# Softplus summed in PSUM by TensorE, and one GpSimd multiply per state, in a selective-scan kernel

### What is the reference?

```python
delta = jax.nn.softplus(dt_r @ W_delta + b_delta)      # dt: 768 channels x 9216 positions
def step(h, inps):
    u_t, dt, B_t, C_t = inps
    dA = jnp.exp(dt[:, :, None] * A)                   # the decay, 16 states for each channel
    h = dA * h + (dt * u_t)[:, :, None] * B_t[:, None, :]
    y = jnp.einsum('bdn,bn->bd', h, C_t) + Dv * u_t
    return (h, y)
```

### What does the change do?

The weights of delta are halved, so that the bank holds delta/2. ScalarE makes |delta/2| and exp(-2|delta/2|), takes the logarithm of one plus that directly, and makes -1 - exp as well. VectorE makes only the rounding error of that sum, from SBUF to SBUF. TensorE adds |delta/2|, the logarithm and the rounding error to the bank with three multiplications by the identity, and ScalarE copies the finished dt from the bank to SBUF, between two decays. GpSimd multiplies all six tiles of a state in one instruction, and the rings of dt*u*B and h have three places instead of two. The steps in which softplus tiles are worked on move a little.

```diff
-DELTA_AT = {2 * k: k for k in range(KT)}
+DELTA_AT = {0: 0, 2: 1, 4: 2, 7: 3, 9: 4, 11: 5}
...
+H_RING, DBU_RING = 3, 3
...
-                b = bb[:, pair % 2, n % 2, :].unsqueeze(1).broadcast_to([128, HALF, T])
-                for half in range(2):
-                    ks = slice(half * HALF, (half + 1) * HALF)
-                    pool.wait_ge(du_ready, KT * c + (half + 1) * HALF)
-
-                    wait(pool, scanned, KT * (g - 2) + (half + 1) * HALF)
-                    pool.tensor_tensor(dbu[:, g % 2, ks, :], du[:, c % 2, ks, :], b, ALU.mult).then_inc(dBu_ready, 1)
+                b = bb[:, pair % 2, n % 2, :].unsqueeze(1).broadcast_to([128, KT, T])
+                pool.wait_ge(du_ready, KT * (c + 1))
+
+                wait(pool, scanned, KT * (g - DBU_RING + 1))
+                pool.tensor_tensor(dbu[:, g % DBU_RING, :, :], du[:, c % 2, :, :], b, ALU.mult).then_inc(dBu_ready, 1)
...
-                act.activation(ee[:, i % 2, :], ee[:, i % 2, :], ACT.Exp, scale=-1.0).then_inc(exp_neg_done, 1)
+                act.activation(ee[:, i % 2, :], ab[:, i % 2, :], ACT.Exp, scale=-2.0).then_inc(exp_neg_done, 1)
+
+            def minus_one_plus_exp(m, i):
+                act.wait_ge(exp_neg_done, KT * m + i + 1)
+                act.activation(ww[:, i % 2, :], ee[:, i % 2, :], ACT.Copy, bias=-1.0, scale=-1.0).then_inc(one_plus_exp, 1)
...
+                act.activation(ll[:, i % 2, :], ee[:, i % 2, :], ACT.Ln, bias=one).then_inc(ln_done, 1)
+
+            def copy_dt(m, i):
+                act.wait_ge(softplus_added, 3 * (KT * m + i + 1))
+
+                wait(act, du_ready, KT * (m - 1))
+                act.copy(dt[:, m % 2, i, :], delta_bank(m, i)[:, :]).then_inc(dt_ready, 1)
...
+                    if k == 2 and (made := piece(g, LOG_AT)):
+                        log_of_sum(*made)
+                    if k == 3 and (made := piece(g, LOG_AT)):
+                        minus_one_plus_exp(*made)
+                    if k == 4 and (made := piece(g, FINISH_AT)):
+                        copy_dt(*made)
...
-                dve.scalar_tensor_tensor(delta, delta, 0.0, ee[:, i % 2, :], ALU.max, ALU.add).then_inc(softplus_head, 1)
...
-                dve.scalar_tensor_tensor(delta, ww[:, i % 2, :], -1.0, delta, ALU.add, ALU.subtract).then_inc(softplus_rest, 1)
...
-                dve.tensor_tensor(dt[:, m % 2, i, :], ll[:, i % 2, :], delta_bank(m, i)[:, :], ALU.subtract) \
-                    .then_inc(dt_ready, 1)
+            def keep_rounding(m, i):
+                dve.wait_ge(one_plus_exp, KT * m + i + 1)
+                dve.scalar_tensor_tensor(cr[:, i % 2, :], ww[:, i % 2, :], 1.0, ee[:, i % 2, :], ALU.add, ALU.add) \
+                    .then_inc(rounding_kept, 1)
...
                 if k == 0:
 
-                    wait(dve, h_turned, TB * (g - 1))
-                    wait(dve, carry_kept, g - 1)
+                    wait(dve, h_turned, TB * (g - H_RING + 1))
+                    wait(dve, carry_kept, g - H_RING + 1)
...
+            def add_to_delta(m, i, made, part):
+                pe.wait_ge(made, KT * m + i + 1)
+                pe.matmul(delta_bank(m, i)[:, :], ident, part[:, i % 2, :], start=False, stop=True, skip_group_check=True) \
+                    .then_inc(softplus_added, 1)
```

More of the change, by code:

```diff
@@ L57 @@
 KT = 4 * D // 128
-HALF = KT // 2
 PAIRS = KT // 2
@@ L214, in vmamba_then_s6 @@
         assert at_taps + 2 * 9 * 128 <= ARENA
[L220 to L223, removed]
+        (dt, du, dbu, h, sc, uu, bb, ab, ee, ww, ll, cr, xd, ys) = lay(0, [
+            2 * KT * T, 2 * KT * T, DBU_RING * KT * T, H_RING * KT * T, SC_RING * UC, 2 * 4 * T, 4 * T,
+            2 * T, 2 * T, 2 * T, 2 * T, 2 * T, T, PAIRS * T])
+        dt, du = (v.rearrange("p (q k t) -> p q k t", q=2, k=KT) for v in (dt, du))
+        dbu = dbu.rearrange("p (q k t) -> p q k t", q=DBU_RING, k=KT)
+        h = h.rearrange("p (q k t) -> p q k t", q=H_RING, k=KT)
         bb = bb.rearrange("p (q i t) -> p q i t", q=2, i=2)
         sc = sc.rearrange("p (q c) -> p q c", q=SC_RING)
-        ee, ww, ll = (v.rearrange("p (q t) -> p q t", q=2) for v in (ee, ww, ll))
+        ab, ee, ww, ll, cr = (v.rearrange("p (q t) -> p q t", q=2) for v in (ab, ee, ww, ll, cr))
         uu = uu.rearrange("p (q j t) -> p q j t", q=2, j=4)
@@ L338, in vmamba_then_s6 @@
         ln_done = sem("ln_done")
-        softplus_head = sem("softplus_head")
-        softplus_rest = sem("softplus_rest")
+        rounding_kept = sem("rounding_kept")
+        softplus_added = sem("softplus_added")
         dt_ready = sem("dt_ready")
@@ L595, in spread_b @@
                 sp.wait_ge(B_stored, 16 * (c + 1))
-                wait(sp, dBu_ready, 4 * (pair - 1))
+                wait(sp, dBu_ready, 2 * (pair - 1))
                 sp.dma_start(bb[:, pair % 2, :, :], bc_d[c % 2, p * 2:p * 2 + 2, :].unsqueeze(0).broadcast_to([128, 2, T])) \
@@ L692, in times_u @@
                 pool.wait_ge(dt_ready, KT * m + i + 1)
-                wait(pool, dBu_ready, 2 * N * (m - 1))
+                wait(pool, dBu_ready, N * (m - 1))
                 pool.tensor_tensor(du[:, m % 2, i, :], dt[:, m % 2, i, :], u_of(m, i), ALU.mult).then_inc(du_ready, 1)
@@ L698, in keep_carry @@
                 pool.wait_ge(scanned, KT * (g + 1))
-                pool.tensor_copy(carry[:, g % N, :], h[:, g % 2, :, T - 1]).then_inc(carry_kept, 1)
+                pool.tensor_copy(carry[:, g % N, :], h[:, g % H_RING, :, T - 1]).then_inc(carry_kept, 1)
             def state(g):
@@ L873, in abs_of_delta @@
             def abs_of_delta(m, i):
[L874 to L877, removed]
+                act.wait_ge(delta_psum, KT * m + i + 1)
+                act.activation(ab[:, i % 2, :], delta_bank(m, i)[:, :], ACT.Abs).then_inc(abs_done, 1)
             def exp_of_abs(m, i):
                 act.wait_ge(abs_done, KT * m + i + 1)
-                act.activation(ee[:, i % 2, :], ee[:, i % 2, :], ACT.Exp, scale=-1.0).then_inc(exp_neg_done, 1)
[L883 to L887, removed]
-            def log_of_sum(m, i):
[L890 to L893, removed]
+                act.activation(ee[:, i % 2, :], ab[:, i % 2, :], ACT.Exp, scale=-2.0).then_inc(exp_neg_done, 1)
+            def minus_one_plus_exp(m, i):
+                act.wait_ge(exp_neg_done, KT * m + i + 1)
+                act.activation(ww[:, i % 2, :], ee[:, i % 2, :], ACT.Copy, bias=-1.0, scale=-1.0).then_inc(one_plus_exp, 1)
+            def log_of_sum(m, i):
+                act.wait_ge(exp_neg_done, KT * m + i + 1)
+                act.activation(ll[:, i % 2, :], ee[:, i % 2, :], ACT.Ln, bias=one).then_inc(ln_done, 1)
[3 more added lines that the diff above has]
+                act.copy(dt[:, m % 2, i, :], delta_bank(m, i)[:, :]).then_inc(dt_ready, 1)
             def decay(g, k):
@@ L939, in _ @@
                     abs_of_delta(*made)
-                if made := piece(g, LOG_AT):
-                    add_one(*made)
                 if is_state(g + 1):
@@ L945, in _ @@
                     exp_of_abs(*made)
-                if made := piece(g, LOG_AT):
-                    log_of_sum(*made)
             barrier(act, 1)
@@ L1104, in _ @@
             dve.tensor_tensor(wx[:, 0, :, :], wx[:, 0, :, :], wx[:, 1, :, :], ALU.add)
+            dve.tensor_scalar(wdl[:, :], wdl[:, :], 0.5, None, ALU.mult)
             dve.tensor_tensor(dps[:, :, 0:2], dps[:, :, 0:2], dps[:, :, 2:4], ALU.add)
@@ L1134, in _ @@
             dve.wait_ge(carry_zeroed, 1)
-            def head_of_softplus(m, i):
-                dve.wait_ge(exp_neg_done, KT * m + i + 1)
-                delta = delta_bank(m, i)[:, :]
-                dve.scalar_tensor_tensor(delta, delta, 0.0, ee[:, i % 2, :], ALU.max, ALU.add).then_inc(softplus_head, 1)
[L1143 to L1147, removed]
-                dve.scalar_tensor_tensor(delta, ww[:, i % 2, :], -1.0, delta, ALU.add, ALU.subtract).then_inc(softplus_rest, 1)
[L1151 to L1157, removed]
-                dve.tensor_tensor(dt[:, m % 2, i, :], ll[:, i % 2, :], delta_bank(m, i)[:, :], ALU.subtract) \
-                    .then_inc(dt_ready, 1)
+            def keep_rounding(m, i):
+                dve.wait_ge(one_plus_exp, KT * m + i + 1)
+                dve.scalar_tensor_tensor(cr[:, i % 2, :], ww[:, i % 2, :], 1.0, ee[:, i % 2, :], ALU.add, ALU.add) \
+                    .then_inc(rounding_kept, 1)
             def scan(g, k):
@@ L1164, in scan @@
                 dve.wait_ge(decay_ready, KT * g + k + 1)
-                dve.wait_ge(dBu_ready, 2 * g + k // HALF + 1)
+                dve.wait_ge(dBu_ready, g + 1)
                 if k == 0:
-                    wait(dve, h_turned, TB * (g - 1))
-                    wait(dve, carry_kept, g - 1)
-                dve.tensor_tensor_scan(h[:, g % 2, k, :], DA[k % 2][:, :], dbu[:, g % 2, k, :], carry[:, n, k:k + 1],
+                    wait(dve, h_turned, TB * (g - H_RING + 1))
+                    wait(dve, carry_kept, g - H_RING + 1)
```

(13 more changed lines are left out.)

### Where does the old version spend its time?

The page is one execution under the profiler, slowest core; times in us unless marked ns, Lnnn a source line. Parts: engine busy times, 40 slices in busy tenths (PEclk is TensorE's granted clock), DMA queues, the critical chain, the costliest instruction groups (busy, mean ns, idle before and its releaser), DMA issues. The chain is left out here.

```text
span 3220.3 us, 41810 instructions; the slowest of 8 cores (3167.8 to 3220.3 us)
## 1 busy us (share of the span) xinstructions
PE 2255.1 (70%) x12536; PEld 1672.5 (52%) x12536; DVE 2799.7 (87%) x2608; ACT 2373.6 (74%) x3849; POOL 2394.9 (74%) x1158
## 2 busy tenths in 40 slices
PE   4966666766766767676676676776766699873269
PEld 1535555555555556565555565665555422331159
DVE  3959999999999999999999999999999664699634
ACT  1448888888888888888888888888888533378512
POOL 1329999999999999999999999998999554311340
PEclk6978999989999998989999989899989755685579
DMA  4140111111101111111122121110111593346430
GB/s 135 66 139 34 44 44 43 53 44 43 54 33 54 52 35 54 43 43 54 33 54 53 33 60 37 46 58 29 48 43 34 132 209 88 99 170 218 170 87 13
DMA packets 89471, 223.99 MB, mean 70 GB/s; under 512 B 14324, under 2 KB 20190, under 8 KB 88319
## 3 DMA queue, kind: packets, MB, share of 16 engines
q1 hardware_dynamic: 85024, 208.34, 21.7%
q0 software_dynamic: 4224, 12.98, 1.4%
HBM read 144.56 MB, written 76.71 MB: 69 GB/s over the span
## 5 line engine op out<-in xcount | busy, mean ns | idle before, releaser
L1170 DVE TENSOR_TENSOR_SCAN arena<-bank,carry,arena 128x512 f32<-128x512 f32 x1728 | 2071.1, 1261 | 34.8 <-ACT bank L899 34.4
L713 POOL TENSOR_TENSOR arena<-arena 128x1536 f32<-128x1536 f32 x576 | 1974.9, 3452 | 0.0
L1452 PE MATMUL bank<-cst,arena 128*128 128x128 f32 x10368 | 1444.3, 296 | 681.0 <-DVE arena L1170 444.1
L1452 PEld LDWEIGHTS bank<-cst,arena 128*128 128x128 f32 x10368 | 1270.7, 154 | 929.3 <-DVE arena L1170 758.9
L899 ACT ACTIVATE bank<-arena,aneg 128x512 f32<-128x512 f32 x1728 | 1195.2, 692 | 268.9 <-DVE arena L1170 265.2
L909 ACT ACTIVATE arena<-bank,cct 128x384 f32<-128x384 f32 x1152 | 650.7, 565 | 13.8 <-issue 7.4
L699 POOL COPY carry<-arena 128x6 f32<-128x6 f32 x288 | 55.5, 193 | 165.4 <-DVE arena L1170 164.1
L694 POOL TENSOR_TENSOR arena<-arena 128x512 f32<-128x512 f32 x108 | 137.6, 1274 | 46.7 <-DVE arena L1158 46.7
L1265 DVE TENSOR_TENSOR_SCAN arena<-arena 128x768 f32<-128x768 f32 x88 | 155.1, 1805 | 7.4 <-ACT arena L998 3.3
L1544 PE MATMUL bank<-arena 96*128 96x384 f32 x288 | 130.5, 616 | 33.5 <-DVE arena L1248 31.6
L1578 PE MATMUL bank<-y,w 128*128 128x384 f32 x576 | 113.5, 347 | 37.8 <-issue 37.8
(11 more groups left out here) (132 smaller groups left out, 1850.6 us busy)
## 6 DMA issues: line engine op xcount, KB each, us to landing
arena<-bc_d SPq DMA_DIRECT2D x144, 512.0 KB, 4.2
h_d<-arena SPq DMA_DIRECT2D x96, 384.0 KB, 2.4
arena<-u_d SPq DMA_DIRECT2D x54, 256.0 KB, 3.9
arena<-u_d SPq DMA_DIRECT2D x54, 128.0 KB, 4.1
z_d<-arena SPq DMA_DIRECT2D x18, 256.0 KB, 2.1
u_d<-arena SPq DMA_DIRECT2D x4, 1152.0 KB, 6.2
yf_d<-arena SPq DMA_DIRECT2D x18, 256.0 KB, 3.9
yb_d<-arena SPq DMA_DIRECT2D x18, 256.0 KB, 3.9
```

The lines of the kernel that those rows point to most:

```text
L713: pool.tensor_tensor(dbu[:, g % 2, ks, :], du[:, c % 2, ks, :], b, ALU.mult).then_inc(dBu_ready, 1)
L1170: dve.tensor_tensor_scan(h[:, g % 2, k, :], DA[k % 2][:, :], dbu[:, g % 2, k, :], carry[:, n, k:k + 1], ALU.mult, ALU.add).then_inc(scanne ...
L1452: return pe.matmul(to, of, ident, start=first, stop=True, is_transpose=True, skip_group_check=True)
```

### How fast was the old version?

| | |
|---|---|
| time, median of 3 runs | 3219.88 us (3217.78 to 3235.7) |
| profiled execution | 3222.12 us, span of its slowest core 3220.3 us |
| busy share of the span | VectorE 87%, GpSimd 74%, ScalarE 74%, TensorE matmul 70% |
| VectorE scans, line 1170 | 1728, 2071.1 us busy, 1261 ns each |
| GpSimd multiplies of three tiles, line 713 | 576, 1974.9 us busy, 3452 ns each |
| ScalarE decays, line 899 | 1728, 1195.2 us busy, 692 ns each |
| ScalarE copy of one 128x512 bank, line 916 | 598 ns each |

### Faster or slower?

The edit cost 0.51% of the run time.

The changed kernel took 3233.25 us against 3219.88 (medians of 11 runs), a ratio of 1.0051 with a 95% interval of 1.0035 to 1.0068: slower by half a per cent, where 2.7% faster was forecast. The profiled execution took 3242.89 us, its slowest core 3241.1.

What follows compares the result with a forecast made beforehand. VectorE and GpSimd were taken to bound the kernel at 8.0 us per state; 7.4 us needed plus 0.3 for GpSimd and ScalarE gave 7.7, about 88 us saved over 288 states: 3132 us, range 3065 to 3205.

Steps and rivals of the forecast that it cites:

- the 0.3 us that the forecast saved in each of 288 states: Scan loop: a state expected to take 7.7 us instead of 8.0, about 88 us saved over 288 states.
- 8.2 us for GpSimd: GpSimd in a state with a dt*u product: about 8.2 us needed, part of it showing as waiting on VectorE.
- VectorE's gain, forecast as 36 + 9 us in 600: Softplus, 27 tiles: three VectorE operations out, one of 0.70 us back, most idle before the second gone; 7.4 us per state.
- The 9.4 us of idle time that were to go: VectorE's idle time before the second softplus operation in 600 us of scan stage; most of it was to go.
- ScalarE's part: One more 0.6 us copy per tile in ScalarE's full steps; 0.3 us per state together with GpSimd's part.
- The wait for all six tiles: Scans must wait for GpSimd's whole six-tile multiply; its part shares 0.3 us per state with ScalarE's copy.
- GpSimd's 6.7 us: GpSimd's one multiply of 3072 elements should take 6.7 us instead of 6.9, at 2.13 ns per element.
- the third place in the rings: A third buffer lets GpSimd run no further ahead, as it still waits for the scans before copying the carry.
- The strongest way to the other side: Six-tile wait and ScalarE's copy stall VectorE 0.8 us in every state, ending near 3240 us; slower had 0.08.

### Why was the prediction wrong?

**The main cause.** The change took three operations from VectorE, each with one input in SBUF and one in a PSUM bank, and put one in their place that reads two tiles of SBUF. In these traces that one doesn't run beside GpSimd's multiplies and products, which also read SBUF: it stands until the running one ends, and GpSimd's next instruction then stands behind it. This block, together with decays that ScalarE now makes later, took the gain: from the first scan to the last the loop got 2.2 us shorter, where the 0.3 us that the forecast saved in each of 288 states make 86 (the forecast rounds this to 88). The timeline of one step of the changed kernel shows the block, in the lines of VectorE and GpSimd alone (VectorE's rounding operation is line 1142; GpSimd's dt*u product is 696, its carry copy 701, its multiply 713):

```profile
1503.18 6.74 POOL L713 TENSOR_TENSOR arena<-arena 128x3072 f32<-128x3072 f32 x1
...
1508.29 2.46 DVE L1154 TENSOR_TENSOR_SCAN arena<-bank,carry,arena 128x512 f32<-128x512 f32 x2 [0.32 <-ACT bank L899]
...
1509.89 1.25 POOL L696 TENSOR_TENSOR arena<-arena 128x512 f32<-128x512 f32 x1
...
1510.66 1.04 DVE L1142 SCALAR_TENSOR_TENSOR arena<-arena 128x512 f32<-128x512 f32 x1
...
1511.10 0.65 POOL L701 COPY carry<-arena 128x6 f32<-128x6 f32 x1
1511.62 2.45 DVE L1154 TENSOR_TENSOR_SCAN arena<-bank,carry,arena 128x512 f32<-128x512 f32 x2
1511.71 6.71 POOL L713 TENSOR_TENSOR arena<-arena 128x3072 f32<-128x3072 f32 x1
```

The product ends at 1511.14; the rounding operation ends at 1511.70; the carry copy, 0.19 us by itself, lasts until 1511.75. Such a step, from its first scan to the first scan of the next state, takes 8.72 us, where the forecast had 8.2 us for GpSimd. It is GpSimd's chain with VectorE's operation in it: 0.3 us until the multiply starts, 6.7 of multiply, 1.25 of product, and about 0.5 from the product's end until VectorE is through its rounding operation and starts the next scan. Neither engine shows a wait for the other there: the blocked time counts as busy, and only the long durations tell of it.

A pair of runs shows the size. With ScalarE's logarithm and its -1 - exp moved from between the decays to the end of the step, and the logarithm added one step later, the kernel took 3321 us, and this operation 5.35 us on average in one step of each chunk. With one of its two SBUF inputs replaced by a PSUM bank in that kernel it took 0.69 us in every step, and the kernel 3181 us, 1.2% less than before the change, with a loop 59 us shorter than before. The replacement leaves the rounding term out, so it measures the block and is no finished remedy. It also lets VectorE wait for one of TensorE's additions and swaps the two last ones, which wasn't tried alone. In the changed kernel itself the same replacement took the operation to 0.66 us and four steps of each chunk from 8.72 to 8.35 us: 1.5 us of a chunk of 128.

The Trainium skill states this on the page "SBUF — State Buffer", section "Who interferes with whom": a VectorE instruction with two SBUF inputs contends with a GpSimd instruction that reads SBUF, over a pair of ports that one of them holds alone. The traces agree: 0.67 us alone, and an end 0.55 us after GpSimd's otherwise.

**VectorE's gain, forecast as 36 + 9 us in 600.** This is the step that failed. It priced the new operation at 0.70 us, from a row with one input in PSUM, and let VectorE run it undisturbed beside GpSimd; it took 0.92 us on average. By the times of the steps, a softplus tile cost VectorE 2.2 us before (8.69 us for the step with the tile's first operations and 7.67 for the next, less two plain steps of 7.08) and 1.77 after (8.72 + 7.21 less the same): 0.43 us saved where the forecast had (36 + 9) / 27 = 1.7. Of the 1.77 us, 0.67 is the operation, 0.35 its blocked time, 0.55 waits for decays; the last 0.2 wasn't taken apart. Per state, VectorE's busy time fell by 0.28 us (124.8 to 120.3 us in a chunk) and its idle time rose by 0.27 (3.40 to 7.65). The 9.4 us of idle time that were to go did go, but the idle time ahead of the scans rose from the 8.0 us of the kernel before, in the row below, to 33.0 in the same 600 us.

```profile
L1170 DVE TENSOR_TENSOR_SCAN arena<-bank,carry,arena 128x512 f32<-128x512 f32 x450 | 540.1, 1261 | 8.0 <-ACT bank L899 7.9
```

**ScalarE's part, forecast within 0.3 us per state.** The forecast put 0.3 us per state on ScalarE's extra copy of dt and on the wait for all six tiles together. It was right that ScalarE makes VectorE wait, but not by the copy of dt: the steps with that copy have under 0.1 us of it. The logarithm and -1 - exp between two decays cost 0.5 us in five steps of a chunk, and the chunk's second and third steps, where ScalarE's copies of y come as well, have 4.0 (1.4 before). VectorE's idle time went from 0.21 us per state to 0.48. But taking these operations from between the decays gave nothing alone: in three of the steps VectorE came to its rounding operation sooner and stood there longer, until the same end of GpSimd's product, and they kept their 8.72 us. Only with both the block and these waits gone did they fall to 7.95 us and the chunk from 128.0 to 124.6.

**The wait for all six tiles.** It costs 0.9 us in one step of sixteen, the chunk's last, and went away with two halves and rings of two. The multiply and the rings alone, with the softplus of before, gave a ratio of 1.0014 (0.9994 to 1.0033), so together they bought nothing that could be measured; of the third place in the rings the forecast had expected nothing. GpSimd's 6.7 us was right. The 8.2 us that the forecast gave it in a state with a dt*u product are not a floor by themselves: three such steps took 7.95 us with the block and the late decays gone.

**The strongest way to the other side** was a stall of VectorE of 0.8 us in every state by the wait for all six tiles and ScalarE's copy. It had about the right time (3240 us) by luck: there was no such stall, but a loop that gained next to nothing and a later start.

**The start was left out.** Before the first scan the six tiles go one after the other, with no scan to hide them. The rounding operations are 5.33 us apart there in the changed kernel (220.43, 225.77, 231.10 us and so on); the first operations of the tiles in the kernel before were 2.80 apart on average (216.81 to 230.83 us in five tiles). TensorE now makes the next delta only behind its last addition to the tile before, which waits for ScalarE and then for VectorE. The first scan also waits for six tiles of dt*u*B. On the slowest core the scans start 17.6 us later, of which 2.3 had gone by when the stage's first operation on u began. By medians of the cores the start is 16.4 us later and the loop 2.2 us shorter, which is the 13 to 16 us by which the kernel is slower. Two runs divide the start: with the changed softplus alone the scans began 14.7 us later than before (255.9 against 241.2 us), with the one multiply and the rings alone 1.7 later. Why the softplus costs that much is read from the traces; a run that was to shorten the start left the tiles 5.19 us apart and tested nothing.

### What carries over to other kernels?

When an operation moves, look where its inputs lie and not only at its size: here a VectorE operation with both inputs in SBUF lasted until GpSimd's running multiply ended, 5.35 us on average at its worst place, beside a multiply of 6.7 us. Look for instructions that grew without more work, since a block of this kind is shown as busy time. Count what the change does before the pipeline is full: a longer chain of hops from engine to engine cost 14.7 us once, more than the 2.2 us that the loop gained.

### What did the hardware show that was not expected?

GpSimd is held by the block as well: its copy of six columns took 0.65 us instead of 0.19 behind VectorE's operation. VectorE's scans, with the decay in PSUM and dt*u*B in SBUF, were not slowed by GpSimd: 1262 ns each on average where GpSimd was busy throughout the scan, and 1283 ns in the 32 scans where it was idle. In the steps without other work on VectorE they start 1.18 us apart.
